# A graph layer's edge stage: the gathers of a group without a scratch fill behind them, and a semaphore for each tile of rows

### What is the reference?

```python
# x: (12500, 64) nodes; src, dst: (200000,), sorted by dst; e: (200000, 41); all f32
total = concatenate([x[src], x[dst], e], axis=-1)
filt  = sigmoid(bn(total @ W1.T + b1, g1, bt1))      # bn: mean and variance over all edges
h     = filt * softplus(bn(filt, g2, bt2))
agg   = segment_sum(h, dst, num_segments=12500)
out   = layernorm(x + x + bn(agg, g3, bt3), axis=-1)
```

### Which lines change?

The scratch tile `pace`, its fill behind each group and the wait for that fill go. The one semaphore of a `rows` buffer becomes four, one for each tile; TensorE waits for the two gathers of a tile ahead of that tile's transpose, where it waited for all eight ahead of the first. For the first groups gathered from `x` it waits for all four ahead of the first transpose.

```diff
--- before.py
+++ after.py
@@ -227,8 +227,6 @@
             reach_row = sb("reach_row", [1, HALVES])
             farthest = sb("farthest", [1, 1])
             iota_p = sb("iota_p", [P, 1])
-            pace = sb("pace", [P, 1280])
-            paced = sem("paced")
             win_col = sb("win_col", [P, WINDOWS])
             z_ps = [stage.enter_context(nc.psum_tensor(f"z_ps{s}", [P, HALF], F32)) for s in range(2)]
             xg_ps = [stage.enter_context(nc.psum_tensor(f"xg_ps{s}", [P, HALF], F32)) for s in range(3)]
@@ -254,7 +252,7 @@
             loaded = [sem(f"loaded{s}") for s in range(2)]
             d_loaded = sem("d_loaded")
             q_low, q_high = ([sem(f"{n}{s}") for s in range(S)] for n in ("q_low", "q_high"))
-            gathered = [sem(f"gathered{s}") for s in range(S)]
+            tile_in = [[sem(f"tile_in{s}_{t}") for t in range(TILES)] for s in range(S)]
             ahead = [sem(f"ahead{s}") for s in range(S)]
             z_stored = [sem(f"z_stored{s}") for s in range(2)]
             turned, xg_ready, hot_ready = (
@@ -393,14 +391,15 @@
                     s = g % S
                     if g >= 2 * S:
                         gp.wait_ge(turned, g - (2 * S if g < 3 * S else S) + 1)
-                    to, done = (rows_ahead[s], ahead[s]) if is_ahead(g) else (rows[s], gathered[s])
+                    to = rows_ahead[s] if is_ahead(g) else rows[s]
                     lists = src_idx[:, g, :] if size is FULL else src_idx_r[:]
                     for t in range(size.tiles):
                         for h in range(2):
                             place = h * size.tiles + t
                             which = lists[:, place:place + 1]
                             gp.indirect_dma_start(out=to[0:size.tile, t, h, :], out_offset=None, in_=table,
-                                                  in_offset=bass.IndirectOffsetOnAxis(ap=which, axis=0)).then_inc(done, 16)
+                                                  in_offset=bass.IndirectOffsetOnAxis(ap=which, axis=0)
+                                                  ).then_inc(ahead[s] if is_ahead(g) else tile_in[s][t], 16)
 
 
                 for t in (ident, fold):
@@ -415,13 +414,9 @@
                 gp.wait_ge(src_in, 16)
                 for g in range(X_GROUPS):
                     gather(g, FULL, x)
-                    gp.memset(pace[:], 0.0).then_inc(paced, 1)
-                    gp.wait_ge(paced, g + 1)
                 gp.wait_ge(p_stored, 16 * BLOCKS)
                 for g in range(X_GROUPS, GROUPS):
                     gather(g, FULL, p_table)
-                    gp.memset(pace[:], 0.0).then_inc(paced, 1)
-                    gp.wait_ge(paced, g + 1)
                 gp.wait_ge(w_in2, (4 + S) * 16)
                 gather(GROUPS, RAGGED, p_table)
 
@@ -431,7 +426,8 @@
 
 
                     if g < S:
-                        pe.wait_ge(gathered[g], 2 * TILES * 16)
+                        for t in range(TILES):
+                            pe.wait_ge(tile_in[g][t], 2 * 16)
                     else:
                         pe.wait_ge(ahead[g - S], 2 * TILES * 16)
                     if g == 0:
@@ -444,12 +440,12 @@
 
                 def turn(g, s, turns, size):
                     lists = turns - (0 if isinstance(g, int) and g < S else 1)
-                    pe.wait_ge(gathered[s], lists * 2 * TILES * 16 + 2 * size.tiles * 16)
                     if isinstance(g, int) and g < X_GROUPS + S:
                         pe.wait_ge(xg_ready, X_GROUPS)
                     else:
                         pe.wait_ge(z_copied, g - S + 1)
                     for t in range(size.tiles):
+                        pe.wait_ge(tile_in[s][t], lists * 2 * 16 + 2 * 16)
                         mm = pe.transpose(xg_ps[s][:, t * size.tile:(t + 1) * size.tile],
                                           rows[s][0:size.tile, t, :, :].rearrange("p h f -> p (h f)"), ident[0:size.tile, 0:size.tile])
                     mm.then_inc(turned, 1)
```

### Where does the old version spend its time?

The page is one execution under the profiler, slowest core; times in us unless marked ns, Lnnn a source line. Parts: engine busy times, 40 slices in busy tenths (PEclk is TensorE's granted clock), DMA queues, the critical chain, the costliest instruction groups (busy, mean ns, idle before and its releaser), DMA issues. The chain is left out here.

```text
span 2708.2 us, 20474 instructions
## 1 busy us (share of the span) xinstructions
PE 892.7 (33%) x5708; PEld 447.6 (17%) x5708; DVE 1029.8 (38%) x1546; ACT 551.1 (20%) x530; POOL 1969.5 (73%) x1870
## 2 busy tenths in 40 slices
PE   4423221222232132222222222222222220177776
PEld 3101000100010010000000000000100000177672
DVE  2224212222332132232213221222222249799997
ACT  1001000000000000000000000000000039799974
POOL 7777777777777777777777777777777741287763
PEclk8555555555555555555555555555555555599998
DMA  7546533444454354354435443477654359899952
GB/s 204 131 116 174 130 93 89 124 111 112 120 132 104 82 148 111 84 138 112 103 90 140 111 112 92 109 185 186 185 141 112 82 172 382 317 304 295 296 155 95
DMA packets 247391, 404.68 MB, mean 149 GB/s; under 512 B 66782, under 2 KB 132124, under 8 KB 234736
## 3 DMA queue, kind: packets, MB, share of 16 engines
q1 hardware_dynamic: 141417, 290.49, 36.0%
q0 software_dynamic: 50048, 51.30, 10.6%
q10 hardware_dynamic: 55819, 61.63, 7.5%
HBM read 295.52 MB, written 107.76 MB: 149 GB/s over the span
## 5 line engine op out<-in xcount | busy, mean ns | idle before, releaser
L402 POOL DMA_INDIRECT rows<-p_table,src_idx x1496 | 1413.0, 945 | 476.1 <-issue 424.1
L477 PE MATMUL z_ps<-into_z,with_w 128*64 128x512 f32 (+1 forms) x784 | 379.1, 1066 | 475.4 <-issue 335.4
L580 ACT ACTIVATE z_sb<-z_ps 128x512 f32<-128x512 f32 x196 | 116.4, 596 | 2001.2 <-remote 808.5
L730 DVE TENSOR_TENSOR z_sb<-z_sb,xg_ps 128x512 f32<-128x512 f32 x141 | 96.7, 686 | 1101.4 <-remote 440.5
L453 PE MATMUL xg_ps<-ident,rows 128*128 128x128 f32 x564 | 156.2, 432 | 802.8 <-DMA rows<-p_table,src_idx 692.0
L453 PEld LDWEIGHTS xg_ps<-ident,rows 128*128 128x128 f32 x564 | 100.3, 216 | 1034.3 <-DMA rows<-p_table,src_idx 855.9
L1046 POOL TENSOR_TENSOR h_buf<-h_buf,s_all 128x1536 f32<-128x1536 f32 x66 | 223.5, 3430 | 59.3 <-ACT h_buf L1017 59.3
L702 DVE TENSOR_TENSOR into_z<-d_in,node_ps 84x1024 f32<-84x1024 f32 x196 | 235.2, 1200 | 68.9 <-DMA d_in<-dst_f 50.8
L423 POOL MEMSET pace<- 128x1280 f32 x187 | 221.2, 1183 | 0.1
L732 DVE BATCH_NORM_STATS2 stats<-z_sb 128x512 f32 (+1 forms) x196 | 135.7, 692 | 89.0 <-DVEq L727 37.2
L730 DVE TENSOR_TENSOR z_sb<-z_sb,q_ps 128x512 f32<-128x512 f32 (+1 forms) x47 | 31.9, 678 | 318.9 <-remote 122.5
(11 more groups left out here) (152 smaller groups left out, 861.0 us busy)
## 6 DMA issues: line engine op xcount, KB each, us to landing
s_all<-edge_mem SPq DMA_DIRECT2D x102, 768.0 KB, 7.6
d_in<-dst_f SPq DMA_DIRECT2D x97, 672.0 KB
edge_mem<-z_sb ACTq DMA_DIRECT2D x97, 512.0 KB
into_z<-e_main SPq DMA_DIRECT2D x98, 336.0 KB
near<-near_mem SPq DMA_DIRECT2D x65, 504.0 KB, 4.9
near_mem<-near_one SPq DMA_DIRECT2D x97, 336.0 KB
rows<-p_table,src_idx POOLq DMA_INDIRECT x1496
agg<-edge_mem SPq DMA_DIRECT2D x8, 768.0 KB
```

The lines of the kernel that those rows point to most:

```text
L402: gp.indirect_dma_start(out=to[0:size.tile, t, h, :], out_offset=None, in_=table, in_offset=bass.IndirectOffsetOnAxis(ap=which, axis=0)).t ...
L477: mm = pe.matmul(to[h * F:(h + 1) * F, 0:w], which(h)[0:height], into_z[s][0:height, h, 0:w], start=first, stop=last)
L580: act.activation(z_sb[s][:, 0:size.half], z_ps[s % 2][:, 0:size.half], ACT.Copy).then_inc(e_copied, 1)
L730: v.tensor_tensor(z, z, xg_ps[s][:, part], ALU.add).then_inc(z_copied, 1)
```

### What were the times without the change?

| | |
|---|---|
| time, median of 3 (lowest to highest) | 2684.45 us (2683.5 to 2687.93) |
| span of the profiled execution | 2708.2 us |
| GpSimd (POOL) busy over the span | 1969.5 us (73%) |
| VectorE (DVE) / TensorE (PE) / ScalarE (ACT) busy | 1029.8 / 892.7 / 551.1 us |
| gathers from `p_table`, first and last start | 96.6 and 2203.8 us |

### Faster or slower?

Run time went down by 8.5%.

| | before | after |
|---|---|---|
| time, median (lowest to highest) | 2683.97 us (2682.83 to 2687.93) | 2457.29 us (2455.82 to 2458.61) |
| ratio, 95% interval | | 0.9154 [0.9141, 0.9167] |
| span of the profiled execution | 2708.2 us | 2456.8 us |
| gathers from `p_table`, first and last start | 96.6 and 2203.8 us | 89.5 and 1955.7 us |
| from the start of the ragged rest's last gather to the end of the span | 498.4 us | 496.2 us |

The kernel is 226.7 us faster, 8.5%. What follows the last gather, the two later stages above all, is within 2.2 us as long as it was, so the gain lies ahead of it, in the edge stage. The profiled execution of before was 24 us longer than its timed ones, that of after was not (2456.8 beside 2457.29 us); the times are therefore compared by the timed runs, and the two traces by their durations.

A forecast was written before the change was run, and what follows sets the result against it. The prediction took GpSimd's gather queue to bound the edge stage: 2684 us less 226 us (217 for table groups, about 9 for x groups) gives 2458 us; with a few us returned to transfer collisions 2463 us, range 2445 to 2560 us.

The forecast's parts named there:

- What bounds the stage: Edge stage: GpSimd's queue sets the pace, 11.15 us a group; TensorE, VectorE, ScalarE and other transfers follow with time to spare.
- The price of one fill: GpSimd's queue behind each group's eighth gather: fill and wait cost 1.46 - 0.30 = 1.16 us; 217 us over 187 groups.
- The semaphores of the tiles: TensorE's transposes in the edge stage: a semaphore for each tile shortens little, since VectorE's add awaits the last tile.
- No backlog: Gather transfers in the edge stage: one group was ready 3.5 us after its last gather ended, so no pause is needed.
- The way to a slower time: Edge stage: transfers fall behind, gathers take 1.15 us instead of 0.94; 84 us more, 2768 us; slower given 0.16.
- a few us return: Edge stage: transfers collide more often with the load of the destinations, which moves the forecast from 2458 to 2463 us.
- GpSimd's long waits "stay": GpSimd's queue: its own long waits, 26.5 us in 17 times, remain after the change.
- "about 9 us": Edge stage, the eight groups gathered from x: taking out fill and wait saves about 9 us more.

### Why was the prediction right, and where three small terms missed?

The kernel became faster by 226.7 us, from 2683.97 to 2457.29 us, because the edge stage is as long as GpSimd's queue of gathers, and the scratch fill stood in that queue once for each group. Taking out the fill and its wait alone gave 2458.16 us; adding the semaphores of the tiles alone left 2682.14 us. That the sum of 2458 us came within 1 us of the time is in part luck: the timed runs of before alone lie over 5 us.

- **What bounds the stage.** The forecast said that GpSimd sets the pace and that the other engines follow the gathers. It held. After the change GpSimd starts a gather every 1.25 us throughout (0.94 us of work, 0.30 us to the next) and waits for nobody; in the 1866 us of the gathers from the table TensorE is busy for 675 us and VectorE for 557 us. The Trainium skill, page "DMA: Bandwidth & Descriptors", section "Anatomy of one DMA — SWDGE (gpsimd) path", lists the generation of descriptors as a small and variable part of a transfer's fixed cost. What part of a gather's time on GpSimd that is, no run here shows; the whole of it, 0.94 us for 128 rows and 0.30 us to the next, about 1500 times, is what the stage is made of.
- **The price of one fill.** It was read from one border of two groups: from the fill's start to the next gather 1.46 us, where 0.30 us stand between gathers, so 1.16 us. With the fill put back beside the new semaphores, the first and the last gather from the table start 2081.6 us apart, without it 1866.2 us apart, with 186 fills between them: (2081.6 - 1866.2) / 186 = 1.16 us. Times 195 groups that is 226 us, the saving that the forecast reckoned, and 226.7 us were measured.
- **The length of the fill, not the stop.** With a fill of 16 columns, 0.13 us, and the same wait behind it, the kernel took 2479.18 us. From the first to the last gather from the table that kernel needs 1886.8 us beside 1866.2 us, so a stop that is short costs 0.11 us a group; the length of the 1280 columns costs the rest.
- **The semaphores of the tiles.** They were forecast to shorten little, since VectorE still waits for the last tile. So it came: they leave one transpose of 0.47 us behind the last landing instead of four of 1.11 us, but this happens while GpSimd is still issuing the gathers of later groups, and by the interval of the run with the semaphores alone they are worth between nothing and 5 us. Without the fill the kernel took 2458.16 us with one semaphore for a buffer and 2457.29 us with one for each tile.
- **No backlog.** The forecast read from one group, ready 3.5 us behind the end of its last gather's work on GpSimd (4.4 us behind its start), that the transfers keep up without the pause. One group was thin ground, but the runs bear it out: in the median a gather lands 3.2 us after its start with the pause and 3.5 us without, the landings of the kernel after don't grow along the stage (median 4.3 us from 100 to 300 us, 2.9 us from 1750 to 1950 us), and none of its gathers from the table held GpSimd for more than 957 ns. The way to a slower time, a queue that fills until a gather takes 1.15 us, did not come about; no run shows that 1.15 us. The same section of the Trainium skill gives about 2.0 us and a term for the bytes as the time of one transfer issued from GpSimd, by which 32 KB take an estimated 2.1 us; the shortest landing here, 2.3 us, is near it, the median under a 56% share of busy transfer engines is 3.5 us.
- **The first term that missed: "a few us return" to collisions of transfers.** The forecast added 5 us to its sum of 2458 us for them and came to 2463 us. No such return shows. The load of the destinations did land behind the need in places, and VectorE waited for it for 34.7 us over the whole kernel (50.8 us before), but GpSimd never waited for what follows its gathers: all of its 456.0 us of idle time ahead of the gathers from the table is the 0.30 us between two. The sum without that addition was the measured time within 1 us.
- **The second: GpSimd's long waits "stay".** The 26.5 us in 17 waits, which the trace of before puts down to "remote", were taken for a part of the kernel. They are in neither the trace after the change nor that of the kernel with the fill put back, which spanned 2682.2 us; the profiled execution that had them spanned 2708.2 us, 24 us more than the timed ones. With the same queue and none of these waits a kernel takes 2682 us, so the timed runs of before, at 2684 us, have room for a few us of them at most, not for 26.5. Where they came from in that one execution is not shown. As the forecast put them at the same length on both sides, its sum did not suffer.
- **The third: "about 9 us" for the eight groups gathered from `x`.** From the first gather to the first one from the table 90.9 us pass before and 83.0 us after, so 7.9 us came. A fill cost the same there (1.18 us), but some of these gathers hold GpSimd for longer than 0.94 us: two of 1.98 and 1.50 us before, three of 1.82, 1.63 and 2.30 us after. Beyond the ordinary 0.94 us that is 1.3 us more after than before.

### What carries over to other kernels?

Where one in-order queue paces a stage, and the trace shows its instructions following one another with a fixed small gap and the others waiting for its results, everything else in that queue adds its length to each round: look for what nobody reads, price it from its own start to the next useful start, less the ordinary gap, and multiply. Finer semaphores behind such a queue let consumers start earlier, which is worth something only where the consumer, and not the queue, ends the round. And compare the profiled execution's span with the timed runs before taking a wait for a property of the kernel.

### What did the runs show that was not expected?

TensorE's busy time is higher by 102 us in the stretch of 1866 us, for the same transposes: with one semaphore for a buffer and no fill it is 572.68 us, with a semaphore for each tile 675.09 us. The view by stretches of the kernel with only the fill taken out:

```profile
90.00:1956.00 1866.00, 572.68 (x1540) 190.28 (x1538) 558.49 (x674) 116.95 (x196) 1410.79 (x1495) 0.55 0.56 137
```

Four transposes in a row take 1.11 us, a single one 0.47 us. The transposes of this stretch are busy for 202.8 us in the one and 312.4 us in the other, while the mean record of one is 427 and 461 ns: in a row their records overlap, and busy time counts an overlap once, so most of the rise is the same work no longer overlapped. The granted clock is 0.55 in the one and 0.51 in the other, both near the lower of TensorE's two levels (1.2 GHz). Why the clock differs wasn't tried. Neither costs time here, since TensorE waits for rows anyway: the two kernels differ by 0.9 us.

The gathers that hold GpSimd for over 1.4 us lie in the first 75 us of every trace, and each of them overlaps a conversion or a subtraction of whole index tables on VectorE. In the kernel before, this is one of them with its neighbour on VectorE:

```profile
71.05 0.95 DVE L671 CAST dst_tf<-s_all 128x1560 f32<-128x1560 int32 x1
71.34 1.50 POOL L402 DMA_INDIRECT s_all<-x,src_idx  x1 [0.30 <-issue]
```

In the kernel after, the longest gather, 2.30 us from 61.95 us on, runs beside a subtraction of 1.78 us that starts at 61.65 us. Whether the one delays the other was not tried. In the kernel after no gather from the table takes over 957 ns, whatever VectorE does beside it.
